# Cross attention of a two-layer decoder: 32-row matmuls, separate bank rings, half-wise sums, and two steps moved across the first border

## The chip, the core and the metric

The kernel runs on one core of a Trainium2 chip. Its time is the device time of one execution in microseconds (us). Three runs of the kernel before took 1171.68, 1173.20 and 1174.57 us; the median is 1173.2 us. The trace is of one further execution, taken by the hardware profiler.

## What is computed

The program is a decoder of two layers on x of shape (4, 256, 256) and a context of shape (4, 256, 64). The change touches the end of the first attention and the whole first cross attention:

```python
# first attention: 16 query heads, 4 key heads, head width 128, causal, then
x = _layernorm(x + _L0_attn_ref(x, ...))
# first cross attention: 32 query heads, 8 key heads, head width 8, keys = values = the context
qh = q.reshape(B, S, KV, G, D).transpose(0, 2, 3, 1, 4)
kh = k.reshape(B, S, KV, D).transpose(0, 2, 1, 3)
vh = v.reshape(B, S, KV, D).transpose(0, 2, 1, 3)
scores = jnp.einsum('bkgsd,bktd->bkgst', qh, kh) / scale
weights = jax.nn.softmax(scores, axis=-1)
out = jnp.einsum('bkgst,bktd->bkgsd', weights, vh)
x = _layernorm(x + out)
```

After it come a mixture of experts, a second gated attention, a graph term and a dense layer.

## The kernel before

The stages follow one another as blocks, and at the end of a block all engines meet. Inside a block each engine has its own instruction list, written in the order of one Python loop, and semaphores tie the lists together.

The cross attention works on eight units: a batch of 256 tokens (u // 2) and a half of the 32 query heads (u % 2). A half has four key heads j and four query heads g to each. Each head fills 32 columns of a stack: 8 with the rounded value, 8 with it again, 8 with the rest, one that carries the negative maximum. So four key heads fill 128 partitions once the stack is transposed. The items of a unit are:

- keys and queries: transposes of the stacks (L837, L850). ScalarE copies them out (L903, L899). The keys are copied four times, each time under a mask that leaves the 32 rows of one key head, in kT.
- maxima: scores by token, 16 matmuls of 128 rows by 512 columns (L861). VectorE reduces each to two maxima per token (L931), and after the sixteenth writes the negatives into the stack (L935).
- queries_shifted: the stack with the maxima, transposed again.
- scores: the same products turned round, 16 matmuls (L870), of which ScalarE takes the exp (L912).
- values: the sums with the context, 4 column groups of 32 side by side (L878). A unit has two such items of 8 matmuls, one for each half of the keys. They add up in two banks of their own; VectorE copies the sums (L943).
- outputs: transposes back (L887), then the reciprocal of the sum of the weights (L948) and the product (L954) on VectorE. With the second half of a batch comes the layer norm: sums (L1897 to L1910), two small ops on ScalarE (L1916, L1918), and the scale (L1923), at an item called normalise.

A list `order` sets how the items of neighbouring units are mixed, in eight slots k of a unit u. Four engines walk through it. All items but values take their banks from one ring of six in that order:

```python
RING, FILLS = 6, {"queries_shifted": 2, "keys": 1, "queries": 2, "scores": 2, "maxima": 2, "outputs": 2}
```

GpSimd builds the query stack of a batch (L967 to L979) from the rounded x, which VectorE casts (L922).

At the border in front, VectorE adds the last batch's attention output to x (L1897), adds the bias (L1902), and does the norm (L1905 to L1923); then all engines meet. In the last heads of attention GpSimd scales the probabilities of each head (L703).

## Time and profile before

| what | value |
|---|---|
| median of three runs | 1173.2 us |
| the profiled execution's own time | 1176.73 us |
| its span, first to last instruction | 1174.9 us |
| TensorE busy (PE) | 1058.0 us, 90% |
| VectorE busy (DVE) | 716.1 us, 61% |
| ScalarE busy (ACT) | 535.6 us, 46% |
| GpSimd busy (POOL) | 502.4 us, 43% |
| cross attention, from one meeting to the next | 310.4 to 466.4 us |
| mean granted clock of TensorE | 0.969 of 2.4 GHz |

The busy shares are means over stages with different limits. The chain that ended last covers only the end of the program, so the cross attention has to be read from its own windows and timelines. A matmul's end is modelled: the next one starts before it, and what counts for the pace is the distance from start to start.

### The profile page before, as it was taken

The numbers are of one execution on the slowest core, as the hardware profiler recorded it, in microseconds if no ns is written. First come the engines' busy times: TensorE is split into PE (matmuls) and PEld (weight loads), VectorE is DVE, ScalarE is ACT, GpSimd is POOL, SyncE is SP. The second block draws the span as 40 slices with busy tenths as digits, with TensorE's granted clock in tenths as the row PEclk, the third lists the DMA queues.
The fourth block names the chain that finished last, engine by engine and source line by source line (L and its number), as shares of the span: only waits on it lengthen the run. The fifth ranks groups of instructions, "written<-read, shape, count | busy, mean of one in ns | idle before, by whom it ended". The sixth has DMA issues, their size and how long they took to land. (4 is left out here: it accounts for less than half of the span.)

```text
span 1174.9 us, 16556 instructions
## 1 busy us (share of the span) xinstructions
PE 1058.0 (90%) x5276; PEld 828.7 (71%) x5276; DVE 716.1 (61%) x1651; ACT 535.6 (46%) x1396; POOL 502.4 (43%) x582
## 2 busy tenths in 40 slices
PE   8789999999699996898999996968998998989995
PEld 3468888888555553576777774756887887877784
DVE  2687585845487874566777646846258267284534
ACT  3235555566366665222222332564465464554324
POOL 1445343432300100355777672749268177184000
PEclk9999999999799999999999998989999999999998
DMA  7000000000300000467431201000000002000001
GB/s 247 1 1 1 2 1 1 1 1 2 101 2 1 1 1 13 108 194 211 106 101 54 72 19 72 1 0 1 1 1 1 1 1 108 2 3 1 1 1 37
DMA packets 37453, 43.22 MB, mean 37 GB/s; under 512 B 20372, under 2 KB 31573, under 8 KB 36727
## 3 DMA queue, kind: packets, MB, share of 16 engines
q1 hardware_dynamic: 37368, 42.16, 12.2%
q8 instruction: 44, 0.72, 0.2%
q14 instruction: 41, 0.34, 0.1%
HBM read 40.98 MB, written 1.18 MB: 36 GB/s over the span
## 5 line engine op out<-in xcount | busy, mean ns | idle before, releaser
L703 POOL TENSOR_SCALAR L_prob<-L_prob,L_rinv 128x128 f32<-128x128 f32 (+1 forms) x256 | 108.7, 437 | 185.1 <-DVE L_rinv L604 184.1
L462 ACT ACTIVATE L_prob<-bank,L_nmx 128x128 f32<-128x128 f32 (+1 forms) x256 | 104.8, 419 | 33.3 <-DVE L_nmx L600 33.1
L278 PE MATMUL bank<-w_hi,L_xh 128*128 128x512 f32 x192 | 90.8, 473 | 20.3 <-DVE L_xl L527 12.9
L1079 ACT ACTIVATE M_silu<-bank 128x512 f32<-128x512 f32 x52 | 31.1, 598 | 162.1 <-PE bank L1050 162.1
L1098 POOL TENSOR_TENSOR M_silu_w<-M_silu,M_spread 128x512 f32<-128x512 f32 x48 | 65.2, 1359 | 70.5 <-issue 29.4
L698 POOL TENSOR_TENSOR L_q_rot<-L_t_cos,L_t_sin 128x512 f32<-128x512 f32 x40 | 51.1, 1278 | 97.8 <-DVEq L576 97.8
L931 DVE TENSOR_REDUCE X_mx<-bank 128x2 f32<-128x512 f32 x128 | 80.3, 683 | 19.5 <-PE bank L861 19.5
L502 ACT ACTIVATE L_probT<-bank 128x384 f32<-128x384 f32 x128 | 62.4, 487 | 53.7 <-PE bank L340 51.5
L912 ACT ACTIVATE X_probT<-bank 128x512 f32<-128x512 f32 x128 | 68.2, 606 | 37.3 <-PE bank L870 37.1
L350 PE MATMUL bank<-L_probT,L_V 128*128 128x256 f32 x256 | 78.2, 388 | 2.6 <-DVE L_outT L656 2.6
L278 PE MATMUL bank<-w_lo,L_xh 128*128 128x512 f32 x192 | 79.0, 412 | 0.0
L278 PE MATMUL bank<-w_hi,L_xl 128*128 128x512 f32 x192 | 78.9, 411 | 0.0
L327 PE MATMUL bank<-L_KT,L_QT 128*128 128x256 f32 x256 | 76.8, 382 | 0.0
L443 ACT ACTIVATE L_QT<-bank 128x512 f32<-128x512 f32 x64 | 37.8, 591 | 82.9 <-PE bank L289 82.8
L599 DVE TENSOR_REDUCE L_nmx<-bank 128x1 f32<-128x128 f32 x128 | 37.0, 289 | 61.6 <-PE bank L330 57.8
L289 PE MATMUL bank<-ident,L_q_rot 128*128 128x128 f32 x320 | 51.1, 284 | 21.4 <-POOL L_q_rot L696 12.7
L1109 DVE TENSOR_TENSOR bank<-bank,M_silu_w 128x512 f32<-128x512 f32 x48 | 33.5, 698 | 60.1 <-POOL M_silu_w L1098 58.3
L363 PE MATMUL bank<-P_wo,L_outT 128*128 128x256 f32 x256 | 68.7, 393 | 0.5 <-DVEq L1900 0.5
L289 PEld LDWEIGHTS bank<-ident,L_q_rot 128*128 128x128 f32 x320 | 39.3, 144 | 39.7 <-POOL L_q_rot L696 19.0
L340 PE MATMUL bank<-ident,L_prob 128*128 128x128 f32 x384 | 63.8, 275 | 3.0 <-POOL L_prob L703 2.5
L363 PE MATMUL bank<-wA,L_outT 128*128 128x256 f32 x256 | 65.7, 380 | 0.0
L656 DVE SCALAR_TENSOR_TENSOR L_outT<-L_gateT,bank 128x256 f32<-128x256 f32 x64 | 26.7, 417 | 59.9 <-PE bank L352 59.9
(305 smaller groups left out, 2891.8 us busy)
## 6 DMA issues: line engine op xcount, KB each, us to landing
M_spread<-comb_rows SPq DMA_DIRECT2D x16, 384.0 KB, 3.7
wA<-in_L_attn_w_qkv SPq DMA_DIRECT2D x4, 1280.0 KB, 12.6
M_spread<-comb_rows SPq DMA_DIRECT2D x16, 256.0 KB, 5.2
raw_g<-in_L_ffn_wg SPq DMA_DIRECT2D x16, 192.0 KB, 3.3
raw_u<-in_L_ffn_wu SPq DMA_DIRECT2D x16, 192.0 KB, 3.8
raw_d<-in_L_ffn_wd SPq DMA_DIRECT2D x8, 384.0 KB, 5.1
ffn_raw<-in_L_ffn_W SPq DMA_DIRECT2D x3, 1024.0 KB, 7.8
wA<-in_L_attn_Wq SPq DMA_DIRECT2D x4, 512.0 KB, 8.0
```

The source lines that it names most:

```text
L278: m = pe.matmul(b_proj[u % 2][:, :], x[:, kc, i * P:(i + 1) * P], ww, start=(kc == 0 and z == 0), stop=(kc == KC - 1 and z == 2))
L289: m = pe.transpose(b_turn[:, s * P:(s + 1) * P], q_rot[:, a % 3, s * P:(s + 1) * P], ident[:, :])
L327: m = pe.matmul(ps[:, P:3 * P], QT[:, par, h, P:T], KT[:, par, j, :], start=False, stop=not gated, skip_group_check=True)
L340: m = pe.transpose(b_pT[:, to * P:(to + 1) * P], prob[:, n % NPROB, s * P:(s + 1) * P], ident[:, :])
L350: pe.matmul(b_out[:, 0:T], V[:, b % 2, 0, j * HD:(j + 1) * HD], probT[:, n % 2, 0:T], start=True, stop=False, skip_group_check=True)
L363: m = pe.matmul(b_y[:, i * C:(i + 1) * C], outT[:, n % 2, i * P:(i + 1) * P], w.wo[:, h, :], start=(h == 0 and i == 0), stop=(h == HQ - 1) ...
L462: m = act.activation(prob[:, n % NPROB, c0:c1], b_score[n % 2][:, c0:c1], ACT.Exp, bias=nmx[:, n % 4, i:i + 1], scale=-1.0, accum_out=rsum ...
L502: act.activation(probT[:, a % 2, :], b_pT[:, 0:384], ACT.Copy).then_inc(probT_ready, 1)
L703: m = pool.tensor_scalar(prob[:, n % NPROB, c0:c1], prob[:, n % NPROB, c0:c1], rinv[:, n % 4, i:i + 1], 1.0, ALU.mult, ALU.mult)
L912: act.activation(probT[:, k, h * 512:(h + 1) * 512], src[:, :], ACT.Exp, scale=scale) .then_inc(read[turn[kind, u, k, h][0]], 1)
L931: dve.tensor_reduce(mx[:, u % 2, i, g, 2 * h:2 * h + 2], src[:, :].rearrange("p (j t) -> p j t", j=2), AX, ALU.max) .then_inc(read[turn[ki ...
L1098: pool.tensor_tensor(self.silu_w[:, n % 2, :], self.silu[:, n % 2, :], weight, ALU.mult)\
```

## The change

- Maxima and scores no longer use masked keys. Each matmul takes the 32 rows of its own head: kT holds the keys once. A maxima item is now 4 matmuls of 32 rows by 256 columns, two heads in turn, which fill a pair of neighbouring banks; VectorE reduces the pair with one instruction. There are 8 such items a unit. A score is one matmul of 512 columns on 32 rows, 16 a unit.
- Maxima and outputs have a ring of two pairs of banks, everything else a ring of three single banks. One bank holds the sums.
- The sums are made for one half of the queries (512 columns) at a time: four values items of 4 matmuls, and a copy after every second.
- The order is new: the shifted queries' transposes stand in slot 1 and their first scores in slot 3, keys and queries in slot 2, values in slots 0, 1, 4 and 5, outputs in slot 0.
- The stack of batch 0 is built by GpSimd during heads of the first attention (`first_stack`). The stack's clearing shrinks to the columns that nothing else writes, and the cast of x is GpSimd's.
- The norm of the last batch is cut in two: the attention block ends with the two adds, made in x itself; statistics, ScalarE's two ops and the scale are in the cross attention, the scale behind the fifth maxima item of unit 0.

The core of the diff:

```diff
@@ attention_stage @@
-            return n >= HQ + r and (n - HQ - r) % HQ == 0 and (not gated or n < NH)
+            return n >= HQ + r and (n - HQ - r) % HQ == 0 and n < NH
...
+                    if not gated and n == NH + LAG + 2:
+                        last = X[:, TPB * (B - 1):TPB * B, :]
+                        dve.wait_ge(y_done, NH)
+                        v = vown.up(dve.tensor_tensor(last, b_y[:, :].rearrange("p (i c) -> p i c", i=TPB), last, ALU.add))
+                        dve.wait_ge(vown.sem, v)
+                        dve.tensor_tensor(last, last, bcast(w.bo[:, :], TPB), ALU.add)
...
+                def first_stack(z):
+                    if z == 0:
+                        pool.wait_ge(projected, len(uses))
+                        pool.memset(cm.qstack[:, 0, :, :, :, 24:32], 0.0)
+                    elif z == 1:
+                        pool.wait_ge(ln.x_new, 1)
+                        pown.up(pool.tensor_copy(cm.first_hi[:, :, :], X[:, 0:TPB, :]))
+                    else:
+                        pool.wait_ge(pown.sem, pown.n)
+                        i, part = divmod(z - 2, 3)
+                        stack_part(pool, part, cm.qstack[:, 0, i], cm.first_hi[:, i, :], X[:, i, :])
...
+                    if not gated and LAST + 2 <= n < LAST + 10:
+                        first_stack(n - LAST - 2)
...
+def stack_part(pool, z, to, x_hi, x):
+    hi = x_hi.bitcast(F32).rearrange("p (j g d) -> p g j d", g=4, d=8)
+    if z < 2:
+        return pool.tensor_copy(to[:, :, :, 8 * z:8 * z + 8], hi)
+    return pool.tensor_tensor(to[:, :, :, 16:24], x.rearrange("p (j g d) -> p g j d", g=4, d=8), hi, ALU.subtract)
@@ cross_attention_stage @@
-    RING, FILLS = 6, {"queries_shifted": 2, "keys": 1, "queries": 2, "scores": 2, "maxima": 2, "outputs": 2}
+    SHIFTED = (2, 3, 0, 1)
...
+            v, i = (u - 1, 2 * (k - 3)) if k >= 3 else (u - 2, 2 * (k + 5))
...
+    PAIRS, SINGLES = 2, 3
+    ring_of = {"maxima": "pair", "outputs": "pair", "keys": "single", "queries": "single", "queries_shifted": "single",
+               "scores": "single"}
...
-        kT = sb("kT", [P, 3, J, T], F32R)
-        probT = sb("probT", [P, 2 * J, G * T])
+        kT = sb("kT", [P, 4, T], F32R)
+        probT = sb("probT", [P, 2, 2 * J, 512])
...
+        ln_last = LayerNorm(lambda n, s, dt=F32: sb("a" + n, s, dt), lambda n: sem("a" + n), ln.r, first=B - 1)
...
+        pair = [cm.psum[:, 2 * s:2 * s + 2, :] for s in range(PAIRS)]
+        single = [cm.bank[2 * PAIRS + s] for s in range(SINGLES)]
+        acc = cm.bank[7]
+        heads = lambda j: slice(SW * j, SW * (j + 1))
...
-                        i, g = tile_of(k)
...
-                            pe.matmul(to[:, :], qT[:, u % 2, g * T + i * P:g * T + (i + 1) * P],
-                                      kT[:, u % 3, 2 * h:2 * h + 2, :].rearrange("p j t -> p (j t)"),
-                                      start=True, stop=True).then_inc(filled[turn[kind, u, k, h][0]], 1)
+                        g, jp = k // 2, k % 2
+                        for i in range(TPB):
+                            for z in range(2):
+                                h = heads(2 * jp + z)
+                                m = pe.matmul(to[:, z, i * T:(i + 1) * T], qT[h, u % 2, g * T + i * P:g * T + (i + 1) * P],
+                                              kT[h, u % 4, :], start=True, stop=True, skip_group_check=True)
...
-                            pe.matmul(to[:, :], kT[:, u % 3, j, c * P:(c + 1) * P],
-                                      qTs[:, u % 2, h * 512:(h + 1) * 512], start=True, stop=True)                              .then_inc(filled[turn[kind, u, k, h][0]], 1)
+                        q, c, j = scores_of(k)
+                        m = pe.matmul(to, kT[heads(j), u % 4, c * P:(c + 1) * P],
+                                      qTs[heads(j), u % 2, q * 512:(q + 1) * 512], start=True, stop=True)
...
+                        q, c = k // 2, k % 2
+                        wait_read(pe, [("scores", u, 4 * k + z) for z in range(J)])
+                        if c == 0 and (u or q):
+                            pe.wait_ge(outT_ready, 2 * u + q)
+                        for j in range(J):
+                            m = pe.matmul(acc[heads(j), :], vstack[:, TPB * b + c, J * half + j, :],
+                                          probT[:, q, J * c + j, :], start=(c == 0), stop=(c == 1))
...
-                        for j in range(J):
-                            m = act.activation(kT[:, u % 3, j, :], src[:, 0:T], ACT.Copy,
-                                               scale=cm.headmask[:, j:j + 1])
+                        act.activation(kT[:, u % 4, :], src[:, 0:T], ACT.Copy).then_inc(read(item), 1)
...
+                ln_last.stats_of(dve, 0, last, vown)
...
+                        dve.tensor_reduce(mx[:, u % 2, :, g, 2 * jp:2 * jp + 2].rearrange("p i j -> p j i"),
+                                          src.rearrange("p j (i t) -> p j i t", i=TPB), AX, ALU.max)\
+                           .then_inc(read(item), 1)
...
+                        if u == 0 and k == 4:
+                            dve.wait_ge(ln_last.rstd_ready, 1)
+                            for i in range(TPB):
+                                m = dve.tensor_scalar(last[:, i, :], last[:, i, :], ln_last.mv[:, 0, i, 0:1],
+                                                      ln_last.rs[:, 0, i:i + 1], ALU.subtract, ALU.mult)
...
+                pown.up(pool.memset(qstack[:, 1, :, :, :, 3 * D:SW], 0.0))
+                for b in range(1, B):
...
+                    v = pown.up(pool.tensor_copy(x_hi[:, :, :], X[:, TPB * b:TPB * (b + 1), :]))
```

TensorE's list in one full unit before, from one pair of maxima to the shifted queries, the keys and queries, the outputs and the values. L861 are maxima, L870 scores, L850 query transposes, L837 key transposes, L878 values, L887 outputs:

```order
L861 MATMUL bank<-X_kT,X_qT 128x512 x2
L870 MATMUL bank<-X_qTs,X_kT 128x512 x2
L850 MATMUL bank<-ident,X_qstack 128x128 x8
L861 MATMUL bank<-X_kT,X_qT 128x512 x2
L870 MATMUL bank<-X_qTs,X_kT 128x512 x2
L861 MATMUL bank<-X_kT,X_qT 128x512 x2
L870 MATMUL bank<-X_qTs,X_kT 128x512 x2
L878 MATMUL bank<-X_probT,vstack 32x512 x8
L861 MATMUL bank<-X_kT,X_qT 128x512 x2
L870 MATMUL bank<-X_qTs,X_kT 128x512 x2
L837 MATMUL bank<-ident,sig 128x128 x2
L850 MATMUL bank<-ident,X_qstack 128x128 x8
```

The same engine after, from the first slot of a full unit to its third. L899 are maxima, L903 scores, L911 values, L917 outputs, L891 and L886 the transposes of queries and keys:

```order
L899 MATMUL psum<-X_kT,X_qT 128x256 x4
L903 MATMUL psum<-X_qTs,X_kT 128x512
L911 MATMUL psum<-X_probT,vstack 32x512 x4
L917 MATMUL psum<-ident,X_outT 128x128 x8
L903 MATMUL psum<-X_qTs,X_kT 128x512
L899 MATMUL psum<-X_kT,X_qT 128x256 x4
L891 MATMUL psum<-ident,qstack 128x128 x8
L903 MATMUL psum<-X_qTs,X_kT 128x512
L911 MATMUL psum<-X_probT,vstack 32x512 x4
L903 MATMUL psum<-X_qTs,X_kT 128x512
L899 MATMUL psum<-X_kT,X_qT 128x256 x4
L903 MATMUL psum<-X_qTs,X_kT 128x512
```

The kinds change more often, each values item is half as large, and there are two maxima items and the values between the shifted transposes and the scores that need them.

VectorE's list at the first border before, from the last attention head to the first maxima:

```order
L1897 TENSOR_TENSOR L_ln_r<-bank,X 128x512
L1902 TENSOR_TENSOR L_ln_r<-L_ln_r,brow 128x512
L1905 BN_STATS L_ln_stats<-L_ln_r 128x6 x2
L1908 BN_AGGR L_ln_mv<-L_ln_stats 128x2 x2
L1910 TENSOR_SCALAR L_ln_ve<-L_ln_mv 128x2
L1923 TENSOR_SCALAR X<-L_ln_r,L_ln_mv,L_ln_rs 128x256 x2
L239 UNCONDITIONAL_BRANCH
L916 UNCONDITIONAL_BRANCH
L922 CAST X_x_hi<-X 128x512
L931 TENSOR_REDUCE X_mx<-bank 128x2 x16
```

And after:

```order
L627 TENSOR_TENSOR X<-psum,X 128x512
L629 TENSOR_TENSOR X<-X,brow 128x512
L239 UNCONDITIONAL_BRANCH
L944 UNCONDITIONAL_BRANCH
L1935 BN_STATS X_aln_stats<-X 128x6 x2
L1938 BN_AGGR X_aln_mv<-X_aln_stats 128x2 x2
L1940 TENSOR_SCALAR X_aln_ve<-X_aln_mv 128x2
L954 TENSOR_REDUCE X_mx<-psum 128x2x2 x5
L966 TENSOR_SCALAR X<-X,X_aln_mv,X_aln_rs 128x256 x2
L954 TENSOR_REDUCE X_mx<-psum 128x2x2 x3
```

Statistics and scale stand behind the meeting of the engines (the two branches), and the cast is gone from VectorE. GpSimd's list in the last heads of attention, after:

```order
L709 TENSOR_SCALAR L_prob<-L_prob,L_rinv 128x256
L717 MEMSET qstack 128x64x8
L709 TENSOR_SCALAR L_prob<-L_prob,L_rinv 128x128
L709 TENSOR_SCALAR L_prob<-L_prob,L_rinv 128x256
L720 CAST first_hi<-X 128x512
L709 TENSOR_SCALAR L_prob<-L_prob,L_rinv 128x128
L709 TENSOR_SCALAR L_prob<-L_prob,L_rinv 128x256
L747 COPY qstack<-first_hi 128x32x8
```

One op of the stack stands behind each head's two products, in eight heads; before there was nothing between them.

## Rows read from the trace of the kernel before

**Rows 1.** Windows: length, busy PE, PEld, DVE, ACT, POOL (count), PEclk, DMA.

```profile
357.48:374.50 17.02, 16.29 (x98) 9.19 (x90) 12.91 (x25) 11.68 (x24) 2.80 (x6) 1.00 0.00 0
374.50:444.60 70.10, 65.26 (x362) 36.01 (x354) 56.31 (x116) 46.69 (x97) 4.08 (x10) 1.00 0.00 1
```

**Rows 2.** Waits, 361 to 439 us: total, times, longest.

```profile
DVE X_mx L931 <- PE bank L861: 8.0, 16, 1.0
...
ACT X_probT L912 <- PE bank L870: 24.3, 22, 2.3
```

**Rows 3.** VectorE's timeline, L935: start, length, instruction.

```profile
328.72 0.20 DVE L935 TENSOR_SCALAR X_qstack<-X_mx 128x32 f32<-128x32 f32 x1
...
340.25 0.20 DVE L935 TENSOR_SCALAR X_qstack<-X_mx 128x32 f32<-128x32 f32 x1
...
444.60 0.20 DVE L935 TENSOR_SCALAR X_qstack<-X_mx 128x32 f32<-128x32 f32 x1
```

**Rows 4.** TensorE's timeline in one unit; x is the count, brackets idle time.

```profile
360.37 1.04 PE L850 MATMUL bank<-ident,X_qstack 128*128 128x128 f32 x8
361.16 0.71 PE L861 MATMUL bank<-X_kT,X_qT 128*128 128x512 f32 x2
362.35 0.70 PE L870 MATMUL bank<-X_qTs,X_kT 128*128 128x512 f32 x2 [0.48 <-issue]
...
363.36 0.62 PE L870 MATMUL bank<-X_qTs,X_kT 128*128 128x512 f32 x2
363.90 1.92 PE L878 MATMUL bank<-X_probT,vstack 128*32 128x512 f32 x16
365.76 0.74 PE L861 MATMUL bank<-X_kT,X_qT 128*128 128x512 f32 x2
```

**Rows 5.** Groups of the whole span: busy time, mean ns, idle before.

```profile
L599 DVE TENSOR_REDUCE L_nmx<-bank 128x1 f32<-128x128 f32 x128 | 37.0, 289 | 61.6 <-PE bank L330 57.8 <-DVE sim L609 0.9 <-DVE L_V L582 0.6
...
L878 PE MATMUL bank<-X_probT,vstack 128*32 128x512 f32 x256 | 30.8, 598 | 1.6 <-ACT X_probT L912 1.6
```

**Rows 6.** VectorE's timeline: reduces, outputs, a norm.

```profile
319.02 9.66 DVE L931 TENSOR_REDUCE X_mx<-bank 128x2 f32<-128x512 f32 x16 [6.54 <-PE bank L861]
...
439.60 0.61 DVE L948 RECIPROCAL X_rden<-bank 128x16 f32<-128x16 f32 x2
...
441.31 0.69 DVE L1897 TENSOR_TENSOR X_ln_r<-X_att,X 128x512 f32<-128x512 f32 x1 [0.58 <-DVE X_att L954]
...
443.11 0.17 DVE L1910 TENSOR_SCALAR X_ln_ve<-X_ln_mv 128x2 f32<-128x2 f32 x1
```

**Rows 7.** Timeline at the first border.

```profile
306.24 0.69 DVE L1902 TENSOR_TENSOR L_ln_r<-L_ln_r,brow 128x512 f32<-128x512 f32 x1
...
310.44 2.04 DVE L922 CAST X_x_hi<-X 128x512 fp32r<-128x512 f32 x1 [0.99 <-PEq L1938]
...
315.47 1.97 PE L850 MATMUL bank<-ident,X_qstack 128*128 128x128 f32 x8 [4.37 <-POOL X_qstack L979]
...
318.22 4.00 PE L861 MATMUL bank<-X_kT,X_qT 128*128 128x512 f32 x10 [0.78 <-ACT X_qT L899]
```

**Rows 8.** GpSimd's timeline: a head's products, the stack's last op.

```profile
290.68 0.82 POOL L703 TENSOR_SCALAR L_prob<-L_prob,L_rinv 128x128 f32<-128x128 f32 x2 [1.68 <-DVE L_rinv L604]
...
358.76 0.73 POOL L979 TENSOR_TENSOR X_qstack<-X,X_x_hi 128x256 f32<-128x256 f32 x1
```

**Rows 9.** Timeline of the last border.

```profile
450.27 4.03 ACT L912 ACTIVATE X_probT<-bank 128x512 f32<-128x512 f32 x8 [0.59 <-PE bank L870]
...
455.26 2.06 ACT L912 ACTIVATE X_probT<-bank 128x512 f32<-128x512 f32 x4 [0.97 <-PE bank L870]
...
459.45 1.29 DVE L943 COPY X_outT<-bank 128x512 f32<-128x512 f32 x2 [6.39 <-PE bank L878]
...
465.41 0.74 DVE L1923 TENSOR_SCALAR X<-X_ln_r,X_ln_mv,X_ln_rs 128x256 f32<-128x256 f32 x2 [0.51 <-ACT X_ln_rs L1918]
```

**Rows 10.** A window with matmuls 32 columns wide.

```profile
474.40:475.90 1.50, 1.50 (x6) 0.49 (x4) 0.00 (x0) 0.57 (x1) 0.00 (x0) 0.81 0.61 150
```

More of the change, by code:

```diff
@@ L735, in cross_attention_stage @@
     NUNIT = 2 * B
[L739 to L740 removed]
+    SHIFTED = (2, 3, 0, 1)
+    order = [("keys", 0, 0), ("queries", 0, 0), ("queries", 0, 1)]
+    for u in range(NUNIT + 4):
         for k in range(2 * J):
```

257 lines of the change are left out of this document (119 added, 138 removed).

## Prediction, made before the result was known

> **What bounds the stage now.** I read the windows of the stage first, then the waits of each engine in it, then TensorE's own timeline through one unit, last the two borders. A unit is one (batch, half); there are eight, and each ends with the small op at L935 that writes its maxima back.
>
> [rows 1]: between 357 and 445 us TensorE is busy 93 to 96% of the time, VectorE 76 to 80%, ScalarE 67 to 69%. [rows 2]: ScalarE waited 24.3 us in 78 for score matmuls and VectorE 8.0 us for maxima matmuls, so both are fed by TensorE. [rows 3]: the first L935 stands at 328.72, the second at 340.25, the eighth at 444.60: the six full units took 104.35 us, 17.4 each. That is the number to beat.
>
> How much of 17.4 is work of TensorE? [rows 4] give start to start: 8 transposes 0.79 (360.37 to 361.16), two 512-column matmuls about 0.21 apart, so 0.46 a pair with its entry, and a values item of 8 output matmuls 1.86 (363.90 to 365.76). A unit has 26 transposes (2.7), 8 maxima pairs and 8 score pairs (7.4), 2 values items (3.7), and some 0.6 where one kind follows another: 14.4. The other 3.0 are waits that the busy share hides, since a matmul's modelled end is late. One shows: after the shifted queries' transposes come the maxima at 361.16, and the scores only at 362.35, since they need ScalarE's copy. So the bound is TensorE in program order, plus waits on one bank ring of six that maxima, scores, transposes and outputs share.
>
> **TensorE's part of the change.** Transposes stay: 2.7 a unit. Values are four items of 4 matmuls, not two of 8. [rows 5] show 256 records of 598 ns, and [rows 4] show 16 of them in 1.92 us, 9.6 us of records: the four column groups of 32 run side by side. An item of 8 is 1.71 us of streaming (16 records of 0.427, four abreast: a record streams 512 columns at twice 0.213) and 0.15 to get out; one of 4 is 0.86 + 0.15, so 4.05 a unit, 0.35 more than now. To get in took 0.12 more (the score pair streams until 363.36 + 0.42 = 363.78, the values start at 363.90).
> Maxima: 32 matmuls of 32 rows x 256 columns in place of 16 of 128 x 512, the same columns in twice the instructions, but two neighbours use different row groups and banks. No row shows row groups abreast. Bounds for an item of 4: 0.21 (two abreast, 2 x 0.107, half of the 0.213) and 0.48 (four in series at the transposes' pace of 0.12, a load and a short matmul). I take 0.30, nearer to the first since the column groups do run abreast: 2.4 a unit, against 1.7 and 3.8.
> The Trainium skill ("TensorE: Matmul & The Clock Gate", Part 3) gives 3.07x for four matmuls of K=32, N=512 in different row groups, and in Part 2 that a load's time goes by its 128 columns whatever its rows. By the first alone an item would be at the lower bound; by the second, with 32 loads where 16 were, at P/1.2 = 107 ns each it would be 0.43, an estimate from that page, and the stage would be near the first rival.
> Scores: still 16 of 512 columns, six of them in three adjacent pairs of two heads, ten alone between other kinds: 10 x 0.25 + 3 x 0.3 = 3.4; all in series 4.0.
> New are changes between the whole array, row groups and column groups. Counting the order of a unit (maxima, score, values, outputs, score / maxima, shifted, score, values, score / maxima, score, keys and queries, score / ...) there are 13, where there were 4 (in and out of two values items), at 0.12 to 0.15 each. Four of the 13 are in the 4.05; nine more at 0.12 are 1.1.
> The Trainium skill ("TensorEngine Tiling (Array Packing)", Key Properties) says that a change of tiling mode, not of tile, drains the engine. The 0.12 to 0.15 around the values items agree with a drain of about that size. By this rule the change pays for what it gains, which is the third rival.
> Sum for TensorE: 2.7 + 4.05 + 2.4 + 3.4 + 1.1 = 13.65 a unit; all in series 2.7 + 4.05 + 3.8 + 4.0 + 1.1 = 15.65.
>
> **VectorE's part.** A reduce of 512 took 0.60 start to start (16 in 9.66), 0.683 long; one of 128 took 0.289 [rows 5, 6]. So 1.03 ns an element, and 1024 elements take 1.14 start to start (bounds 1.05, no fixed part, and 1.21, two of today's). Eight are 9.1 (9.7 now). L935 0.25, two copies 1.3 [rows 9], one reciprocal of 32 in place of two of 16 (0.61 for two, [rows 6]) and the two products, 0.85. On even units the norm's sums (441.31 to 443.28, 2.0, [rows 6]) and the scale (0.74). The cast of x moves to GpSimd. VectorE has 11.5 in an odd unit, 14.2 in an even one, 12.9 in the mean.
>
> **A unit walked through.** With two pair banks TensorE can be two maxima items ahead. It is slow in slots 0 to 2 (maxima 0.3, score, values, outputs, score: 2.7; shifted in place of outputs: 2.9; keys and queries: 1.9) and fast in slots 3 to 7 (0.8, 1.8, 1.8, 0.8, 0.8), where VectorE decides. An odd unit: the fourth maxima item is filled at 7.5 + 0.6 = 8.1, then four reduces and a copy (5.2) until the next unit's first item gets its banks, 13.4. In an even one the scale waits for ScalarE's rstd, which stands behind the queries' copies of slot 2, until some 8.8; the scale, four reduces and the copy (6.0) make 14.8. I count a wait of 0.6 a unit that I don't see. Unit 2 has no outputs, unit 3 no norm, unit 7 no keys and queries to follow: 12.8 + 13.4 + 14.8 + 13.4 + 14.8 + 12.6 + 6 x 0.6 = 85.4. Saved: 104.35 - 85.4 = **18.9**. The wait for shifted queries goes because their transposes stand in slot 1 and the first score in slot 3. What is late next is VectorE: after the change it should hardly wait in slots 3 to 7.
> ScalarE: 16 exps at 0.51 (8 in 4.03, [rows 9]), four copies of the same width at up to 0.6, one copy of keys, half as wide, in place of four, 0.5: 11.1, under 13.4, so it hides; it would show if a unit came down to 11.
> First units: unit 0, 8 reduces and the last norm's scale, 9.1 + 0.85 = 9.95, against 319.02 to 328.72 = 9.7: 0.25 lost. Unit 1, 8 reduces, 9.7 against 11.53: 1.8 gained.
>
> **First border.** Now [rows 7]: the second add 306.24 to 306.93, then the norm; VectorE ends at 309.45 (310.44 less 0.99), the stage opens at 310.44; GpSimd must clear and fill the stack, so that TensorE waits 4.37 us for L979 until 315.47; maxima from 318.22, first reduce 319.02. After: statistics and scale cross the border, so it opens at 306.93 + 0.99 = 307.92, 2.5 earlier. The stack lies ready: two key transposes (0.45, by the 1.97 of eight), queries from 308.4, and 2.75 later, as now, the maxima: 311.15, the first reduce at 311.95. **7.1** saved in all. The statistics (some 1.2) run on VectorE before 311.95.
> Price: eight GpSimd ops in the last heads of attention. GpSimd has 1.68 idle of every 2.50 there, and the longest op is 0.73 [rows 8], behind a head's products: nothing. Without that cover it would be up to 8 x 0.73 = 5.8, less the idle. In the stage GpSimd's work is some 5 us a batch under two units of 14: nothing.
>
> **Last border** [rows 9]. From the last L935 to the end of the last exp were 457.32 - 444.60 = 12.7. After: transposes and copies 2.2, then 4 exps of unit 6 and 16 of unit 7 at 0.51 are 10.2, and 0.6 of waits: 13.0, 0.3 lost. From there to the scale's end were 466.15 - 457.32 = 8.8; the last values item is half (0.85 less), the last copy half (0.60), one reciprocal less (0.35): 1.8 gained. Together **1.5**.
>
> **Sum**: 7.1 - 0.25 + 1.8 + 18.9 + 1.5 = 29.05. The profiled execution took 1176.7 (span 1174.9 and 1.8 around it), so its like would take 1147.7. The three runs have a median of 1173.2, 3.5 below; I give the time on their footing: 1173.2 - 29.05 = **1144**. Later stages hold the same instructions, and start earlier.
>
> **Rivals.**
> 1. Row groups don't run abreast, or loads set the pace: TensorE 15.65 and 0.6 a unit for six units, less 1.0 for the first and the last: 96. It saves 8.3 in place of 18.9, and 0.3 goes in the tail: **1155**. For it: no row shows row groups at work, and loads double. Against: the column groups' rows. The mark would be maxima items of 0.45 and more, and VectorE waiting for them. 0.17.
> 2. VectorE and TensorE mesh better than walked: no hidden waits (3.6 more), items at 0.21 (0.7 on the odd units, 2 in all): **1138**. Against: today's unit hides 3.0 of waits. 0.10.
> 3. Slower: each change of array mode costs far more than at the values items, where both sides hold few matmuls. Thirteen stand in each of eight units, 104. The 29 us are eaten at 0.28 more for each, and at 0.5 each in place of 0.13 (0.37 x 104 = 38) the time is **1182**. For it: the count triples, and half of them are between 32-row matmuls and transposes, which no row shows. Against: 0.12 and 0.15 in [rows 4]. 0.04.
> 4. The clock falls. With 32 of 128 rows in use, the granted clock could drop to 1.2 GHz in the stage; 13.6 then becomes 27 a unit, some 80 us slower than forecast, **1225**. Against: at 474.4 the clock rose to 0.81 on average in the middle of matmuls only 32 columns wide [rows 10]. 0.02.
> The forecast has 0.67: today's trace bounds both engines on this side of 15.
>
> **Range and chances.** The forecast's own spread is the 0.6 a unit (0 to 1.2, 3.6 either way) and the item of 0.21 to 0.35. Taking in most of rivals 1 and 2 the range is 1136 to 1158. A measurement of this kernel tells 0.3%, 3.5 us, from nothing. Forecast, 1 and 2 are faster (0.94, less 0.01 for a mishap at POOL), same 0.01, slower 0.06 with 3 and 4.
>
> **What would show it.** L935's successor eight times, 13 to 15 apart, longer on units with a norm; reduces of 1.2 us back to back in slots 3 to 7; maxima items of about 0.3 start to start; the stage opening 1 us behind the attention's second add, with TensorE's queries at once behind the keys; GpSimd's products in attention at their old 2.50 pace. Wrong would be: TensorE gaps at each change of kind, a PEclk under 1.00 in mid stage, or VectorE waiting for maxima matmuls in slots 3 to 7.

## The result: 11.5 us faster, where 29 were forecast

The changed kernel took 1162.38 us (median of four executions, 1158.56 to 1167.82), against 1173.88 of the kernel before on the same chip: a ratio of 0.990, 95% interval 0.988 to 0.992. A second set of six executions, run later on another chip, gave 1159.96 and 0.987 (0.985 to 0.990) to the kernel before there. The sign was right; the size was not, and the time lies above the range of 1136 to 1158.

The profiled execution took 1167.82 us, with a mean granted clock of 0.955 (before: 0.969). Two of the other three took 1158.6 at 0.963, so a difference of 9 us between executions of one kernel goes with the clock. The trace below is that of the slowest execution, and the median loses less. By the profiled executions the miss is 20.1 us (1167.82 against 1147.7), by the medians 18.4.

### The profile after

The busy shares, and the row of the granted clock in 40 slices of 29 us (9 is 90% or more):

```profile
PE 1054.8 (90%) x5404; PEld 821.6 (70%) x5404; DVE 708.3 (61%) x1575; ACT 528.2 (45%) x1372; POOL 503.7 (43%) x588
PEclk9999999999869997999999998989999999999998
```

TensorE's share is what it was, 90%. What is new in the clock is the 6 of slice 12, 321 to 350 us, in the first third of the cross attention, and the 7 of slice 16, at its end: both were 9 before. (Slice 11, around the first border, was a 7 before and is an 8.) Its windows of the changed kernel, from the first reduce through the eight units (each to the small op that writes the maxima back, L959) to the stage's end, answer to [rows 1, 3]. The columns are length, busy PE, PEld, DVE, ACT, POOL (count), granted clock, DMA share, GB/s:

```profile
310.89:322.57 11.68, 6.50 (x40) 4.68 (x40) 9.89 (x10) 1.58 (x3) 0.96 (x2) 0.65 0.86 222
322.57:334.88 12.31, 11.92 (x61) 8.31 (x61) 9.42 (x9) 7.89 (x15) 0.00 (x0) 0.64 0.00 0
334.88:353.21 18.33, 17.79 (x105) 8.92 (x106) 10.99 (x11) 11.37 (x22) 3.50 (x8) 0.68 0.00 1
353.21:368.98 15.77, 15.03 (x110) 7.99 (x106) 11.63 (x14) 10.63 (x22) 0.00 (x0) 0.89 0.00 1
368.98:384.32 15.34, 14.46 (x110) 7.32 (x106) 14.23 (x22) 11.30 (x25) 4.82 (x12) 1.00 0.00 1
384.32:400.24 15.92, 15.18 (x110) 7.71 (x106) 11.63 (x15) 10.51 (x22) 0.00 (x0) 0.90 0.01 2
400.24:415.22 14.98, 14.11 (x110) 7.16 (x106) 13.87 (x22) 11.24 (x25) 0.00 (x0) 0.99 0.01 2
415.22:429.82 14.60, 13.50 (x100) 6.33 (x92) 11.54 (x14) 9.15 (x19) 0.00 (x0) 0.89 0.00 0
429.82:459.22 29.40, 21.55 (x117) 8.25 (x109) 10.72 (x30) 13.21 (x29) 0.00 (x0) 0.77 0.00 1
```

The same windows of the kernel before, for units 0 to 2 and the tail (from the last maxima written back to the stage's end):

```profile
319.02:328.72 9.70, 8.38 (x29) 4.99 (x28) 9.66 (x17) 2.54 (x6) 0.00 (x0) 0.88 0.45 114
328.72:340.25 11.53, 10.59 (x50) 6.32 (x54) 10.27 (x18) 9.45 (x20) 2.79 (x6) 1.00 0.00 1
340.25:357.48 17.23, 16.57 (x98) 9.30 (x94) 12.53 (x23) 11.98 (x25) 0.00 (x0) 1.00 0.00 1
...
444.60:466.42 21.82, 13.49 (x89) 6.75 (x89) 8.12 (x23) 10.88 (x24) 0.00 (x0) 0.96 0.00 1
```

Read the clock column first. In the kernel before it is 0.88, 1.00 and 1.00 in units 0 to 2, 0.96 in the tail, and 1.00 from 357 to 445 us, units 3 to 7 [rows 1]. Here it is 0.65, 0.64 and 0.68 in units 0 to 2, some 0.89 in units 3, 5 and 7, and 0.77 in the tail. A clock of 0.50 is 1.2 GHz, 1.00 is 2.4; a window between the two holds a stretch at the lower level. In windows of half a microsecond, from the first reduce to the stage's end, such stretches come to some 52 of 148 us in the changed kernel, and to 4.5 of 147 in the kernel before. Units 4 and 6 alone ran at 1.00 and 0.99; they took 15.34 and 14.98, where 15.4 were forecast.

What a stretch costs is seen in TensorE's timeline of the changed kernel. The columns are start, length, instruction, count, and idle time before it. Both pieces lie in unit 2, the first at 1.2 GHz, the second, behind 347 us, at 2.4:

```profile
340.12 1.94 PE L911 MATMUL psum<-X_probT,vstack 128*32 128x512 f32 x8
341.98 0.79 PE L903 MATMUL psum<-X_qTs,X_kT 32*128 32x512 f32 x1
...
348.35 0.49 PE L903 MATMUL psum<-X_qTs,X_kT 32*128 32x512 f32 x1
348.35 0.50 PE L899 MATMUL psum<-X_kT,X_qT 32*128 32x256 f32 x4
348.69 0.39 PE L903 MATMUL psum<-X_qTs,X_kT 32*128 32x512 f32 x1
349.02 1.07 PE L911 MATMUL psum<-X_probT,vstack 128*32 128x512 f32 x8
350.01 0.50 PE L903 MATMUL psum<-X_qTs,X_kT 32*128 32x512 f32 x1
```

The same values item takes 1.86 us from start to start at the lower level (340.12 to 341.98) and 0.99 at the upper (349.02 to 350.01), where 1.01 was forecast.

VectorE at the first border of the changed kernel answers to [rows 7]:

```profile
306.28 0.69 DVE L629 TENSOR_TENSOR X<-X,brow 128x512 f32<-128x512 f32 x1
307.95 0.75 DVE L1935 BATCH_NORM_STATS2 X_aln_stats<-X 128x6 f32<-128x256 f32 x2 [0.98 <-PEq L1968]
...
310.89 2.36 DVE L954 TENSOR_REDUCE X_mx<-psum 128x4 f32<-128x1024 f32 x2 [1.71 <-PE psum L899]
```

The stage opens 0.98 behind the second add, as forecast (307.9), and the first reduce stands at 310.89, 8.1 us earlier than the 319.02 of before [rows 6] and 1.1 earlier than forecast.

### The profile page after: what moved, and what is told of

Same layout as the page of the kernel before. It is cut to its first block and busy times, and to the rows that moved or that the text cites. A ratio compares the mean times of both kernels' runs of the same rounds, so it can differ in the third digit from the quotient of the medians.

```text
span 1166.0 us, 16764 instructions
## 1 busy us (share of the span) xinstructions
PE 1054.8 (90%) x5404; PEld 821.6 (70%) x5404; DVE 708.3 (61%) x1575; ACT 528.2 (45%) x1372; POOL 503.7 (43%) x588
## 5 line engine op out<-in xcount | busy, mean ns | idle before, releaser
L462 ACT ACTIVATE L_prob<-psum,L_nmx 128x128 f32<-128x128 f32 (+1 forms) x256 | 105.0, 419 | 33.2 <-DVE L_nmx L600 33.0
L278 PE MATMUL psum<-w_hi,L_xh 128*128 128x512 f32 x192 | 90.5, 471 | 19.1 <-DVE L_xl L527 11.9
L940 ACT ACTIVATE X_probT<-psum 128x512 f32<-128x512 f32 x128 | 68.0, 603 | 38.9 <-PE psum L903 38.5
L954 DVE TENSOR_REDUCE X_mx<-psum 128x4 f32<-128x1024 f32 x64 | 75.9, 1218 | 12.8 <-PE psum L899 12.7
L350 PE MATMUL psum<-L_probT,L_V 128*128 128x256 f32 x256 | 78.2, 388 | 2.6 <-DVE L_outT L662 2.6
L278 PE MATMUL psum<-w_lo,L_xh 128*128 128x512 f32 x192 | 78.7, 410 | 0.0
L278 PE MATMUL psum<-w_hi,L_xl 128*128 128x512 f32 x192 | 78.6, 409 | 0.0
L327 PE MATMUL psum<-L_KT,L_QT 128*128 128x256 f32 x256 | 77.3, 384 | 0.0
L363 PE MATMUL psum<-P_wo,L_outT 128*128 128x256 f32 x256 | 68.6, 393 | 0.5 <-DVEq L1926 0.5
L363 PE MATMUL psum<-wA,L_outT 128*128 128x256 f32 x256 | 65.7, 380 | 0.0
```

The lines of the kernel that those rows point to most:

```text
L278: m = pe.matmul(b_proj[u % 2][:, :], x[:, kc, i * P:(i + 1) * P], ww, start=(kc == 0 and z == 0), stop=(kc == KC - 1 and z == 2))
L327: m = pe.matmul(ps[:, P:3 * P], QT[:, par, h, P:T], KT[:, par, j, :], start=False, stop=not gated, skip_group_check=True)
L350: pe.matmul(b_out[:, 0:T], V[:, b % 2, 0, j * HD:(j + 1) * HD], probT[:, n % 2, 0:T], start=True, stop=False, skip_group_check=True)
L363: m = pe.matmul(b_y[:, i * C:(i + 1) * C], outT[:, n % 2, i * P:(i + 1) * P], w.wo[:, h, :], start=(h == 0 and i == 0), stop=(h == HQ - 1) ...
L462: m = act.activation(prob[:, n % NPROB, c0:c1], b_score[n % 2][:, c0:c1], ACT.Exp, bias=nmx[:, n % 4, i:i + 1], scale=-1.0, accum_out=rsum ...
L940: act.activation(probT[:, q, J * c + j, :], src, ACT.Exp, scale=scale).then_inc(read(item), 1)
```

## Where the forecast and the stage part

The stage ended at 459.22; the forecast put it at 466.42 - 29.05 = 437.37. Lengths in us, granted clock in brackets; "light" is the experiment with one unused matmul behind each early maxima item, told below.

| piece | before | forecast | after | light |
|---|---|---|---|---|
| first reduce at | 319.02 | 311.95 | 310.89 | 310.50 |
| units 0 and 1 | 21.23 | 19.65 | 23.99 (0.65, 0.64) | 21.27 (1.00, 1.00) |
| unit 2 | 17.23 | 13.4 | 18.33 (0.68) | 13.74 (1.00) |
| units 3 to 7 | 87.12 | 72.0 | 76.61 (0.89 to 1.00) | 75.02 (0.88 to 1.00) |
| tail, to the stage's end | 21.82 | 20.3 | 29.40 (0.77) | 27.15 (0.92) |
| stage's end | 466.42 | 437.37 | 459.22 | 447.68 |

(The forecast's pieces add up to 437.3.) Two pieces carry most of the miss of 21.9: units 0 to 2, 9.3, and the tail, 9.1. Units 3 to 7 add 4.6, and the first reduce gives 1.1 back. The theory after this reading was: (A) the clock falls to 1.2 GHz in stretches that the kernel before did not have; (B) the tail is, besides, in an order in which TensorE cannot feed ScalarE. The rivals were the prediction's own: row groups that don't run abreast, and changes of array mode that cost more than 0.12.

## Experiments

All ratios are to the kernel before on the same chip, with 95% intervals.

### Two unused matmuls behind each early maxima item

```diff
                     if kind in ring_of:
                         m.then_inc(filled(item), 1)
+                    if kind == "maxima" and u < 2:
+                        for _ in range(2):
+                            pe.matmul(acc[:, 0:256], ident[:, :], kstack[:, 0, :], start=True, stop=True)
...
```

The bank `acc` is not in use before unit 2, and its content is overwritten there.

> The changed kernel with two added matmuls (identity by the key stack, 128 rows, 256 columns, into the idle sum bank, never read) behind each of the 16 maxima items of units 0 and 1. Theory clock: units 1 and 2 took 12.3 and 18.3 us at a mean granted clock of 0.64 and about 0.6 because TensorE, fed with short 32-row matmuls between waits, falls to 1.2 GHz; with the added work the clock is back at 1.00 by unit 1, unit 1 takes 9.7 to 10.5, unit 2 at most 15, and the kernel takes 1153 to 1156 us. Theory order (TensorE's program order starves ScalarE and VectorE whatever the clock): unit 2 stays at 17 or more, and the kernel takes 1162 or up to 3 more.

Measured: 1168.9 us, 0.996 (0.993 to 0.998): slower than the changed kernel. Units 0 and 1 took 30.0 us together, 6 more than without: the unused work stood in the way, and unit 1 alone took 14.0, not 9.7 to 10.5. But unit 2 ran at 1.00 and took 13.91 in place of 18.33. So the 4.4 us of unit 2 are the clock's, and the price was too high. Further on nothing changed: units 4, 5 and 7 ran at 0.90, and the tail took 29.38 at 0.77.

### Masked keys in the new order

The changed kernel with maxima and scores of 128 rows on masked keys, as before; order, rings, sums and borders are the new ones.

```diff
-                                m = pe.matmul(..., qT[h, u % 2, ...], kT[h, u % 4, :], ...)
+                                m = pe.matmul(..., qT[:, u % 2, ...], kT[:, u % 4, 2 * jp + z, :], ...)
...
```

The scores' matmul changes in the same way, and ScalarE copies the keys four times, each time under a mask.

> The changed kernel, but maxima and scores use keys masked to one head over all 128 rows again (four copies of the keys on ScalarE), so no row groups; rings, order and borders as changed. Theory clock, in the form that few rows in use let the clock fall: mean clock of the stage back above 0.95, units 1 and 2 at 10 to 11 and 15, units 3 to 7 longer by 0.9 to 2 since four maxima matmuls go in series (0.43 to 0.48 an item), kernel 1155 to 1162. Theory order: the clock is no better, units 3 to 7 take 16 to 17, kernel 1165 to 1170.

Measured: 1165.71 us, 0.994 (0.992 to 0.996). The clock was 1.00 in all of units 2 to 7 and 0.97 in the tail, 0.79 and 0.87 in units 0 and 1. Units 2 to 7 took 97.3 us: the new order, the rings, the half-wise sums and the paired reduces are worth 7.0 of the 104.35 [rows 3] without any row group. The clock was the one that theory clock expected, the lengths of units 3 to 6 (16.7 to 16.9) and the time those of theory order. TensorE's timeline of this kernel, in unit 5:

```profile
398.03 0.50 PE L903 MATMUL psum<-X_qTs,X_kT 128*128 128x512 f32 x1
398.37 0.65 PE L899 MATMUL psum<-X_kT,X_qT 128*128 128x256 f32 x4
398.85 0.63 PE L903 MATMUL psum<-X_qTs,X_kT 128*128 128x512 f32 x2
399.31 0.63 PE L899 MATMUL psum<-X_kT,X_qT 128*128 128x256 f32 x4
```

A maxima item of 4 takes 0.48 (398.37 to 398.85), the two scores 0.46. In the changed kernel, above, the score and the maxima item start together at 348.35, and with the second score they take 0.67, until 349.02. In series at these paces they would take 0.94. So row groups run abreast. Nor do loads set the pace: a score and an item of four matmuls, each with its load, start at 348.35, and the next score 0.34 behind them. The first rival is false, though its 1155 came nearer to the time than the forecast.

### The two halves of the change apart

The border part alone (the stack built early, the norm split) on the kernel before, and the changed kernel without it. The part in question is the one of the diff under `attention_stage` and `first_stack`, with the `ln_last` lines.

> The kernel before with the first border's part alone: first stack built in the attention, last norm's statistics and scale in the stage; maxima, scores, rings and order as before. The border by itself: first maxima reduce about 8 us earlier, so 1173.9 less 7.5 is 1166 to 1167. If the stage's clock then starts lower and stays low for longer, or the time is given back in unit 0, 1168 to 1171.

> The changed kernel without the border's part: whole norm in the attention, GpSimd builds the first stack at the stage's start. If both parts add up: 1162.4 plus 7.5, 1169 to 1171. Theory clock adds: a longer idle stretch of TensorE in front, so units 0 to 2 stay at 1.2 GHz as in the changed kernel, about 42 us from the first reduce to the end of unit 2.

Measured: border alone 1167.23 us, 0.995 (0.993 to 0.997), stage ended 6.25 earlier than before; stage alone 1168.96, 0.994 (0.991 to 0.997), stage ended 6.43 later than with the border. The two ratios multiply to 0.989; the whole change has 0.990 and 0.987. So the border gave what it was asked for, and the rest of the change some 6 us (1174.89 less 1168.96) of the 22 forecast for it. In the traces the stage alone gained only 0.8 (its end at 465.65): that execution took 1174.89 at a clock of 0.949, the slowest of ten (the fastest 1163.17). In it the clock of units 0 to 2 was 0.50, 0.64 and 0.68: the clock falls there without the early start. With the border alone the first reduce stood at 311.71, 7.3 earlier than before, and units 0 and 1 gave back 0.9 of it at clocks of 0.80 and 0.86.

### The tail in another order

Behind the last maxima item the list is rewritten: values and outputs of unit 6 stand between scores of unit 7, and the values items of unit 7 as late as their sums allow.

```diff
+    end = S(a, 8, 9, 10) + V(a, 0) + S(a, 11, 12) + V(a, 1) + S(a, 13) + [("queries_shifted", z, h) for h in range(2)]
+    end += S(a, 14, 15) + V(a, 2) + S(z, 0, 1) + V(a, 3) + S(z, 2, 3) + [("outputs", a - 1, 0)] + S(z, 4, 5, 6)
+    end += [("normalise", NUNIT // 2 - 2, 0)] + S(z, 7) + V(z, 0) + S(z, 8, 9) + V(z, 1) + S(z, 10, 11)
...
+    order = order[:cut] + end
```

> The changed kernel with another order behind the last maxima item: the last shifted queries' transposes ahead of unit 6's last scores and of the outputs, and values and outputs spread between scores two or three apart. The tail took 29.4 us (429.82 to 459.22) where the forecast had 20.3. Theory order: ScalarE starved behind values and outputs in TensorE's list; then the tail falls to 22 to 25 us and the kernel gains 4 to 7. Theory clock: the tail is long because it runs at 1.2 GHz for 9 us; the order alone gains 0 to 2, and the clock of the tail stays under 0.85.

Measured: 1161.94 us, 0.989 (0.987 to 0.991), the stage's end at 452.57, 6.65 earlier than in the changed kernel, 4.8 of it in the tail: 24.62 at a clock of 0.96. The gain of 4 to 7 us in the kernel's time did not come: by its median it cannot be told from the changed kernel. The stretches behind the stage differ by some us from one execution to the next (703.4 to 708.7 us over all profiles of this study), and here they were at their longest. What the tail of the changed kernel lost is seen in its ScalarE:

```profile
436.15 2.04 ACT L940 ACTIVATE X_probT<-psum 128x512 f32<-128x512 f32 x4
438.78 1.09 ACT L940 ACTIVATE X_probT<-psum 128x512 f32<-128x512 f32 x2 [0.59 <-PE psum L903]
441.27 3.11 ACT L940 ACTIVATE X_probT<-psum 128x512 f32<-128x512 f32 x6 [1.40 <-PE psum L903]
448.27 1.08 ACT L940 ACTIVATE X_probT<-psum 128x512 f32<-128x512 f32 x2 [3.89 <-PE psum L903]
450.12 1.58 ACT L940 ACTIVATE X_probT<-psum 128x512 f32<-128x512 f32 x3 [0.77 <-PE psum L903]
```

and in its TensorE at the same time:

```profile
443.62 1.94 PE L911 MATMUL psum<-X_probT,vstack 128*32 128x512 f32 x8
445.48 1.97 PE L917 MATMUL psum<-ident,X_outT 128*128 128x128 f32 x8
447.38 0.79 PE L903 MATMUL psum<-X_qTs,X_kT 32*128 32x512 f32 x2
```

Before 448.27 ScalarE waited 3.89 us for a score that stood on TensorE behind a pair of values items and the outputs. Both ran at 1.2 GHz: the windows of the changed kernel show 0.53 and 0.52 there, and 1.00 before and after:

```profile
436.00:438.60 2.60, 2.28 (x13) 0.67 (x12) 0.73 (x2) 2.16 (x6) 0.00 (x0) 1.00 0.00 0
438.60:442.30 3.70, 2.96 (x14) 0.73 (x12) 0.69 (x1) 2.12 (x5) 0.00 (x0) 0.53 0.00 0
442.30:449.30 7.00, 7.00 (x29) 2.82 (x28) 0.85 (x3) 3.11 (x7) 0.00 (x0) 0.52 0.00 0
449.30:453.00 3.70, 2.87 (x23) 0.53 (x19) 0.81 (x2) 1.63 (x4) 0.00 (x0) 1.00 0.00 0
```

So order and clock both have a hand in the tail. The masked kernel parts them: it has the old order there, at a clock of 0.97. Its tail, and the same pair of exps in it:

```profile
432.68:458.11 25.43, 18.96 (x117) 8.06 (x109) 10.60 (x30) 13.04 (x28) 0.00 (x0) 0.97 0.00 1
447.36 1.09 ACT L942 ACTIVATE X_probT<-psum 128x512 f32<-128x512 f32 x2 [1.44 <-PE psum L903]
```

At nearly the whole clock the old order takes 25.43, and the wait of 3.89 is 1.44. Of the changed kernel's 29.40, then, some 4 go with the clock, and the old order costs about 1 against the new one's 24.62 (an estimate, since the masked kernel has no row groups). The new order gained mostly because the clock stayed at 0.96 in it; why it stayed there is not shown.

### Full rows for one kind only

Scores on 128 masked rows with maxima in row groups, and the reverse. In both, neighbouring items change between 32-row and 128-row matmuls far more often than in either pure form.

```diff
-                        m = pe.matmul(to, kT[heads(j), u % 4, c * P:(c + 1) * P], qTs[heads(j), ...], ...)
+                        m = pe.matmul(to, kT[:, u % 4, j, c * P:(c + 1) * P], qTs[:, ...], ...)
...
```

> The changed kernel with masked keys over 128 rows for the scores alone; maxima stay in row groups. Theory clock, few rows in use: the clock of units 3 to 7 is 0.97 to 1.00 (0.89 to 1.00 in turns as changed), tail at 1.00; units 3 to 7 take 14.3 to 15.5, the kernel 1155 to 1160. If it needs both kinds in full rows: clock as changed, kernel 1162 to 1166.

> The changed kernel with masked keys over 128 rows for the maxima alone (four in series, 0.47 an item); scores stay in row groups. Theory clock: units 0 and 1 hold the clock as with both in full rows (unit 1 11 to 12, unit 2 15), units 3 to 7 15.5 to 16.5 at 0.97 or more, tail at about 0.8 since it has no maxima, kernel 1160 to 1164. Theory order: units 3 to 7 over 16 with the clock as changed, kernel 1166 or more.

Measured: full scores 1174.88 us, 1.000 (0.998 to 1.002); full maxima 1188.98, 1.013 (1.010 to 1.016), the only kernel here slower than before. Full scores missed both expected ranges, and full maxima lay far above the 1160 to 1164 of theory clock. The profile with full scores is of its slowest execution (1185.09). TensorE's timeline of the kernel with full scores, at full clock:

```profile
395.07 0.73 PE L903 MATMUL psum<-X_qTs,X_kT 128*128 128x512 f32 x2
395.74 0.50 PE L899 MATMUL psum<-X_kT,X_qT 32*128 32x256 f32 x4
396.17 0.50 PE L903 MATMUL psum<-X_qTs,X_kT 128*128 128x512 f32 x1
396.60 1.07 PE L911 MATMUL psum<-X_probT,vstack 128*32 128x512 f32 x8
```

A maxima item between two scores now takes 0.43 (395.74 to 396.17), and the pair of scores 0.67 where it is 0.46 among its own kind: each change costs some 0.1 to 0.2, an estimate from these two. Three scores and one maxima item take 1.53 here (395.07 to 396.60); in the pure masked form they are 0.48 + 1.5 x 0.46 = 1.17, and in the changed kernel some 1.0. At a clock of 1.00 units 3 and 5 took 17.57 and 17.64, 0.9 more each than the masked form's 16.66 and 16.74, though their maxima are in row groups. So changes of mode cost time, somewhat more than the 0.12 that the sum had for each, and less than the third rival's 0.28 and 0.5 more. Where the kinds alternate they eat the gain; the changed kernel escapes it because maxima and scores share one mode. The Trainium skill ("TensorEngine Tiling (Array Packing)", Key Properties) says that a change of tiling mode drains the engine, while a change of tile does not; the 0.67 for a score, a maxima item and a score in row groups, against 0.43 for a row-group maxima item alone between full scores, agree.

The clock fell in both mixed forms too: 0.50 and 0.50 in units 0 and 1 with full scores, 0.76 and 0.81 in units 4 and 5 (23.4 and 23.8 us) with full maxima. With full maxima the units at 1.00 show the share of the changes alone: units 2, 3, 6 and 7 took 18.02, 19.07, 19.15 and 16.59, 2.2 to 2.4 more each than the masked form's 15.85, 16.66, 16.85 and 14.39. Units 4 and 5, at 0.76 and 0.81, took 6.6 and 7.1 more, so some 4.5 of each is the clock's.

### One unused matmul in place of two

One unused matmul behind each maxima item of units 0 and 1, and one behind the second queries item.

```diff
+                    if kind == "maxima" and u < 2 or item == ("queries", 0, 1):
+                        for _ in range(1):
+                            pe.matmul(acc[:, 0:256], ident[:, :], kstack[:, 0, :], start=True, stop=True)
```

> The changed kernel with one unused matmul (128 rows, 256 columns, 0.43 us) behind each maxima item of units 0 and 1 and behind the first queries. With two of them, unit 0 took 16.8 in place of 11.7, unit 1 14.0, unit 2 13.9 in place of 18.3. Theory clock: unit 0 12 to 13.5, unit 1 10 to 11, unit 2 14, kernel 4 to 6 us faster than the changed one. If one is too little to hold the clock: unit 2 stays at 17 to 18, and the kernel is no faster.

Measured: 1159.18 us, 0.987 (0.983 to 0.991), profiled at 1155.53. Its windows of units 0 to 4:

```profile
310.50:321.28 10.78, 10.27 (x62) 6.15 (x62) 9.88 (x11) 1.47 (x3) 1.24 (x3) 1.00 0.96 251
321.28:331.77 10.49, 10.49 (x76) 7.13 (x75) 9.45 (x10) 7.22 (x14) 0.00 (x0) 1.00 0.00 1
331.77:345.51 13.74, 13.05 (x103) 6.26 (x106) 10.87 (x11) 11.48 (x24) 3.49 (x8) 1.00 0.01 2
345.51:359.77 14.26, 13.52 (x110) 6.96 (x106) 11.63 (x15) 10.59 (x22) 0.00 (x0) 1.00 0.00 1
359.77:375.10 15.33, 14.44 (x110) 7.31 (x106) 14.23 (x23) 11.27 (x25) 4.81 (x12) 1.00 0.00 1
```

This is the run that settles the walk of a unit. At 1.00 units 2, 3 and 4 took 13.74, 14.26 and 15.33; the forecast had 13.4, 14.0 and 15.4. The eight units took 110.0 us, 8.9 less than in the changed kernel, with 17 instructions more. In units 5 and 7 (0.89 and 0.88) and in the tail (0.92) low stretches stayed. But the profiled execution is this kernel's fastest of four (the others reached 1163.48), and the one of the changed kernel its slowest. By medians the unused matmuls gain 1 to 3 us, which is within what these runs can tell. What the trace settles is what the row-group walk takes at full clock, not how much the edit is worth.

### Both together, and the changed kernel again

> The changed kernel with both single edits together: one unused matmul behind each maxima item of units 0 and 1 and behind the second queries item, and the reordered list behind the last maxima. If the granted clock in the first units and the order of the tail are two separate causes, the gains add: the stage opens at 310.5 us, the eight units end as with the unused matmuls alone (the last near 420.5), and the tail takes the 24.6 to 25.4 us of the reordered one, so that the stage ends near 445.5 us, 2 us before the 447.7 of the unused matmuls alone, and the kernel takes 1151 to 1157. If the tail's gain came from the clock alone (27.15 us at 0.92 with the unused matmuls, 24.62 at 0.96 with the new order), the tail keeps 27 us, the end stays at 447.5 and the kernel at 1156 to 1160. The rival that the first units give back what they win (the waits of later units take it) has the eighth stamp at 424 or later.

> The changed kernel once more, beside the run with both edits on the same chip, to see what its own executions differ by. If its granted clock in the first units varies from run to run, the stage that took 148.3 us in the first profile (stamps of units 0 to 2: 11.68, 12.31, 18.33) ends elsewhere this time, by some us; if the loss of clock is fixed by the order of the work, the stage's length and the stretches below full clock stand where they stood, within 1.5 us, and what varies between 1158.6 and 1167.8 lies in other stages. The median is expected between 1159 and 1166.

Measured: both edits 1154.66 us (1153.01 to 1157.87), 0.984 (0.981 to 0.987), the fastest kernel of this study; the changed kernel beside it 1159.96 (1156.79 to 1164.88), 0.987 (0.985 to 0.990). The two intervals meet at 0.985 to 0.987, the medians are 5.3 us apart: most likely faster than the changed kernel, and beyond doubt faster than before. The stage of the combined kernel:

```profile
310.85:325.35 14.50, 14.06 (x62) 8.58 (x62) 10.16 (x11) 1.58 (x3) 0.91 (x2) 0.71 0.66 178
325.35:337.39 12.04, 12.04 (x76) 8.25 (x75) 9.44 (x9) 7.32 (x14) 0.00 (x0) 0.86 0.00 0
337.39:351.15 13.76, 13.09 (x106) 6.26 (x106) 10.89 (x12) 11.50 (x24) 3.50 (x8) 1.00 0.01 2
...
426.21:450.85 24.64, 17.58 (x117) 7.09 (x109) 10.69 (x30) 13.37 (x29) 0.00 (x0) 0.96 0.00 0
```

The tail took 24.64, as with the new order alone (24.62), and 2.5 less than with the unused matmuls alone (27.15): the two gains add. The first part of the expectation failed: the same instructions that ran units 0 and 1 at 1.00 in one execution ran them at 0.71 and 0.86 in this one (26.5 us in place of 21.3), and the stage ended at 450.85, not 445.5. Unit 2 was again at 1.00. So unused matmuls make the low stretch in units 0 and 1 shorter or absent, not surely absent.

The changed kernel's own loss repeats: in the second profile the eight units and the tail took 11.68, 12.31, 18.34, 14.25, 16.97, 15.95, 14.97, 14.58 and 29.39, at clocks of 0.65, 0.64, 0.68, 0.99, 0.90, 0.90, 0.99, 0.90 and 0.77. Only the low stretch of unit 3 moved to unit 4. This execution too was the slowest of its set (1164.88; the others 1156.79 to 1162.26), so both traces show the changed kernel at its worse end.

## Why the prediction was wrong, point by point

**The clock (rival 4): the step that failed.** The forecast priced every item at 2.4 GHz and gave the fall of the clock a chance of 0.02, as a loss of the whole stage, 80 us. What the runs show is between: stretches of 3.5 to 13.5 us at 1.2 GHz, in units 0 to 2, in units 3, 5 and 7, and in the tail. [rows 10] were read as evidence against it, since the clock rose there among matmuls 32 columns wide. They show that one such stretch could rise; they say nothing on matmuls of 32 rows between waits. The prediction named "a PEclk under 1.00 in mid stage" as a mark against itself, and that is what came. Between the traces of the changed and of the light kernel lie 8.9 us in the units and 2.3 in the tail; between executions of the changed kernel alone, 9 us in the whole (0.955 and 0.963). The clock is not all of the miss: the light kernel's units with the new order's tail would end the stage at 445.2 (420.53 + 24.64, an estimate from the two traces), 7.8 behind the forecast. Of these the tail has 4.3, units 3 to 7 have 3.0 (two of them at 0.88 and 0.89), units 0 and 1 have 1.6, and unit 2 has 0.3, less 1.4 at the first reduce.

**The tail: mis-sized.** 20.3 was forecast from the last L959 to the end, 29.40 was measured. The part behind the last exp held: 458.95 - 451.70 = 7.25 to the end of the scale, forecast 7.0. The part ahead of it was 21.9, not 13.0. I had added up ScalarE's work (20 exps at 0.51) with 0.6 for waits, and never walked TensorE through the list there, where values items and outputs stand ahead of scores. At nearly the whole clock the same stretch was still 17.1 in the new order (427.95 to 445.05, tail at 0.96) and 17.9 in the old one (432.68 to 450.59 in the masked kernel, 0.97). So some 4 us of the 8.9 are the clock's and some 4 to 5 the sum's, and the 12.7 of before was no proof of 13.0, since another list stood there.

**Units 0 and 1: a gain that became a loss.** Forecast 1.6 us saved together; 2.8 lost in the changed kernel, and nothing won or lost in the light one (21.27 against 21.23, the unused matmuls' own time in it). The sum counted VectorE alone for these two units: 9.95 and 9.7. At 1.2 GHz TensorE was busy 11.92 of unit 1's 12.31 us, and set the pace. For unit 0 the sum was good where the clock was: 10.00 at 0.85 in the kernel with the new tail. An unused matmul of 128 rows between row-group items took 0.63 to the next item (310.39 to 311.02 in the light run), not the 0.43 expected, and TensorE was busy for all of the light unit 1 (10.49 of 10.49); no run shows unit 1 at the whole clock without them.

**Full units: the walk held where the clock did.** 13.74, 14.26 and 15.33 against 13.4, 14.0 and 15.4. The values item was 0.99 (1.01 forecast), the row groups run abreast as taken (0.67 for an item and two scores, with its entry). The Trainium skill ("TensorE: Matmul & The Clock Gate", Part 3) gives the gain of row groups as 3.07x for four; here two heads alternate and the scores lie alone, and with the clock at 1.00 the row-group kernel's units 2 to 4 took 43.3 us where the masked one's took 49.4. What was dearer is the change from eight transposes to a row-group item: the queries' took 1.05 and the outputs' 1.03 to the next item (336.95 to 338.00 and 346.05 to 347.08 in the light run), where the masked form takes 0.79 and 0.85 (353.61 to 354.40 and 351.98 to 352.83). That is 0.2 to 0.26 for a change priced at 0.12, and the 0.6 a unit held in reserve covered it.

**VectorE.** Its work was sized right: 11.63 and 14.23 busy in units 3 and 4, 11.5 and 14.2 forecast. Two reduces of 1024 elements took 2.36 together, as 1.14 start to start says, and its waits for maxima, in units 3 to 7, answer to [rows 2]. The waits of the changed kernel there (353.21 to 429.82), as total, times, longest:

```profile
DVE X_rden L975 <- PE psum L917: 6.3, 5, 2.0
DVE X_outT L972 <- PE psum L911: 3.1, 3, 1.3
DVE X_mx L954 <- PE psum L899: 2.6, 4, 1.0
```

The wait for maxima fell from 8.0 to 2.6. In its place stands one that the walk did not have: 1.3 us a unit for the outputs' transposes (6.3 in five units; 4.8 in the light kernel).

**First border: right in mechanism and near in size.** 7.1 forecast with the wait for the stack gone; 8.1 at the first reduce, 6.25 to 6.43 at the stage's end. GpSimd's products in the last heads of attention kept their pace, so their price was nothing, as said.

**Modes (rival 3): a real cost, at a smaller size.** The two mixed forms show that a change costs time, some 0.1 to 0.2 us each and up to 0.26 behind transposes. The rival needed 0.28 or more on top of the 0.12 in the sum, and it did not come.

**What stays open.** Why the clock falls in some units and not in others (3, 5 and 7 in one execution of the changed kernel, 4, 5 and 7 in the next), and why unit 0 and 1 of the same instructions ran at 1.00 once and at 0.71 and 0.86 once, is not settled. In the changed kernel's units the low stretches come behind maxima items with waits between them; but the masked form has such waits too, with 0.79 and 0.87 in units 0 and 1 and then 1.00 to the last unit. Full rows for one kind alone did not hold the clock. No run parts the waits from the rows in use.

## What to carry to other kernels

When a change makes TensorE's work in a stage shorter or thinner, price it at both levels of the granted clock and give the lower one a real chance, stretch by stretch, not for the whole or not at all. Walk each end of a pipeline in program order with every engine, the tail above all: a sum over one engine's work is a lower bound, not a forecast. Before packing matmuls into row groups, see that neighbours in the order are in the same mode; otherwise the changes take back what the rows give.

## What the runs showed of the hardware that I had not expected

- The granted clock was at 0.50 for 13.5 us on end (333.0 to 346.5) in a unit in which TensorE was shown busy 97% of the time (unit 2: 17.79 of 18.33), and for the whole of unit 1 with full scores, busy 15.29 of 15.29 us. A busy share near 100% did not go with a full clock.
- Unused matmuls changed the clock of later work: in all three kernels that had them unit 2 ran at 1.00 (13.7 to 13.9 us), against 0.68 (18.3 us) in the four profiled executions of row-group kernels without them.
- A change between 32-row groups and 128 rows costs some 0.1 to 0.26 us: 0.43 for a maxima item between full scores, 0.67 for a pair of full scores where 0.46 is their own pace, 1.05 for eight transposes ahead of row groups where 0.79 is theirs ahead of full rows.
- Executions of one kernel on one chip spread by 7 to 12 us: 1163.17 to 1174.89 us for the stage alone, 1165.24 to 1172.21 for the border alone, 1169.24 to 1180.88 for the kernel before. Against that an edit worth 1 to 3 us is hard to see in the time; the trace shows it.
